# Delta rule: output projection one tile later, V copied by ScalarE, and both diagonal blocks of a head in one PSUM bank

### What is the reference?

```python
def step(S_state, inp):
    q_t, k_t, v_t, g_t, beta_t = inp
    S_state = S_state * jnp.exp(g_t)[..., None, None]
    kv = jnp.einsum('bhkv,bhk->bhv', S_state, k_t)
    delta = (v_t - kv) * beta_t[..., None]
    S_state = S_state + k_t[..., None] * delta[..., None, :]
    o_t = jnp.einsum('bhkv,bhk->bhv', S_state, q_t)
    return (S_state, o_t)
...
of = of * jax.lax.rsqrt(jnp.mean(of * of, axis=-1, keepdims=True) + EPS)
of = of * (1.0 + norm_weight.astype(jnp.float32))
o = of.astype(hidden_states.dtype) * jax.nn.silu(z)
out = o.reshape(b, s, V_DIM) @ W_out.T
```

### What does the change do?

The output projection of tile t - 2 is spread over the four groups of the preparation of tile t (`project`), into bank 5. ACT copies it to `kt`, and the residual, its statistics and the norm follow in levels 1 and 2; the projections of the last two tiles stand behind the loop. ACT copies V in place of DVE. The turning into X and the product Y go by `each`: one set of heads after the other, for each head the LO and the HI block into the same bank, in place of `both`, which alternated between two banks. DVE makes W for the first set of heads after group 2 and for the second after group 3, and PE waits for them one by one.

PE:

```diff
-                    elif piece == 9:
-                        if t == 0:
-                            pe.wait_ge(sem("g_o_in"), 16)
+
+                def project(t, g):
+                    if t == 0 and g == 0:
+                        pe.wait_ge(sem("g_o_in"), 16)
+                    if g == 0:
                         for r in range(2):
                             B.emptied(pe, ("oT", t, r))
-                        o = B.fill(pe, ("out", t), 6)
-                        for k in range(VD_T):
-                            mm = T.matmul(o[:], oT[:, k, :], w_o[:, k, :], start=(k == 0), stop=(k == VD_T - 1))
+                        B.fill(pe, ("out", t), 5)
+                    for k in (2 * g, 2 * g + 1):
+                        mm = T.matmul(m.bank[5][:], oT[:, k, :], w_o[:, k, :], start=(k == 0), stop=(k == VD_T - 1))
+                    if g == NG1 - 1:
                         B.filled(("out", t), mm)
...
+
+                def each(what):
+                    for i in range(8):
+                        for n in range(2):
+                            mm = square(*what, n, i)
+                    return mm
 
...
-                    pe.wait_ge(sem("g_X1T"), 2 * t + 2)
-                    o = [B.fill(pe, ("X", t, q, 0), 4 + q) for q in range(2)]
-                    ends = both(*[(o[q], lambda r, n, i, q=q: W[q][r, i, :], lambda r, n, i: m.ident[r, r]) for q in range(2)])
+                        if t >= 2:
+                            project(t - 2, g)
                     for q in range(2):
-                        B.filled(("X", t, q, 0), ends[q])
+                        pe.wait_ge(sem("g_X1T"), 2 * t + q + 1)
+                        o = B.fill(pe, ("X", t, q, 0), 4 + q)
+                        B.filled(("X", t, q, 0), each((o, lambda r, n, i: W[q][r, i, :], lambda r, n, i: m.ident[r, r])))
                     for lv in range(1, TOP + 1):
                         for q in range(2):
                             B.emptied(pe, ("X", t, q, lv - 1))
-                        o = [B.fill(pe, ("Y", t, q, lv), q) for q in range(2)]
-                        ends = both(*[(o[q], lambda r, n, i, q=q: MT[r, 8 * q + i, r], lambda r, n, i, q=q: X[q][r, i, :]) for q in range(2)])
-                        for q in range(2):
-                            B.filled(("Y", t, q, lv), ends[q])
+                            o = B.fill(pe, ("Y", t, q, lv), q)
+                            B.filled(("Y", t, q, lv), each((o, lambda r, n, i: MT[r, 8 * q + i, r], lambda r, n, i: X[q][r, i, :])))
...
                         for i in range(8):
                             mm = T.matmul(o[LO, i * 64:(i + 1) * 64], Y[q][HI, i, :], xt[HI, 8 * q + i, HI], start=True, stop=True)
                         B.filled(("XO", t, q), mm)
-                    if t:
-                        state(t - 1, 2 * TOP + 1)
+                for g in range(NG1):
+                    project(NT - 2, g)
                 for piece in range(PIECES):
                     state(NT - 1, piece)
+                    if piece == 8:
+                        for g in range(NG1):
+                            project(NT - 1, g)
```

ACT and DVE:

```diff
+                def projected(t):
+                    B.empties(("out", t), nc.scalar.copy(kt, B.read(act, ("out", t))[:]))
+
+                def spread(t):
+                    act.wait_ge(sem("g_mv"), t + 1)
+                    rstd_act(nc, act, chain, rs[:, t:t + 1], mv[:, t, 1:2], m.eps_ln[:], 1.0, sem("g_rs"))
...
+                    if t >= 2:
+                        projected(t - 2)
                     for q in range(2):
                         evacuate(("X", t, q, 0), X[q])
...
+                        if t >= 2 and lv == 1:
+                            spread(t - 2)
...
-                    if t:
-                        state(t - 1, 2 * TOP)
+                    for q in range(2):
+                        o = B.read(act, ("V", t, q))[HI, :].rearrange("p (h l) -> p h l", h=8)
+                        B.empties(("V", t, q), nc.scalar.copy(Y[q][HI], o))
                     if before:
                         before.act(act, DELTA_LAST[t])
                     for q in range(2):
                         o = B.read(act, ("XO", t, q))[LO, :].rearrange("p (h l) -> p h l", h=8)
                         B.empties(("XO", t, q), nc.scalar.copy(XT[t % 2][LO, 8 * q:8 * q + 8, HI], o))
-                    if t:
-                        state(t - 1, 2 * TOP + 1)
+                projected(NT - 2)
                 for piece in range(PIECES):
                     state(NT - 1, piece)
+                    if piece == 0:
+                        spread(NT - 2)
+                    if piece == 8:
+                        projected(NT - 1)
+                spread(NT - 1)
...
-                    elif piece == 9:
-                        o = B.read(dve, ("out", t))
-                        B.empties(("out", t), V.tensor_tensor(m.x[:, t, :], m.x[:, t, :], o[:], ALU.add))
-                        B.emptied(dve, ("out", t))
-                        layer_norm_stats(nc, dve, chain, sem, "g", t, m.x[:, t, :], stat[:], mv[:, t, :])
-                    elif piece == 11:
-                        norm_tail(nc, dve, sem("g_rs"), chain, sem, "g", m.x, t, m.x[:, t, :], mv[:, t, :], rs[:, t:t + 1])
+
+                def residual(t):
+                    B.emptied(dve, ("out", t))
+                    chain.step(V.tensor_tensor(m.x[:, t, :], m.x[:, t, :], kt, ALU.add))
+                    layer_norm_stats(nc, dve, chain, sem, "g", t, m.x[:, t, :], stat[:], mv[:, t, :])
+
+                def normed(t):
+                    norm_tail(nc, dve, sem("g_rs"), chain, sem, "g", m.x, t, m.x[:, t, :], mv[:, t, :], rs[:, t:t + 1])
...
-                    for q in range(2):
-                        dve.wait_ge(sem("g_MTI"), NG1 * t + 2 * q + 2)
-                        for r in (LO, HI):
-                            ins = V.tensor_tensor(W[q][r], MT[r, 8 * q:8 * q + 8, r], over(m.level0T[r, :], 8), ALU.mult)
-                        ins.then_inc(sem("g_X1T"), 1)
+                        if g >= 2:
+                            q = g - 2
+                            dve.wait_ge(sem("g_MTI"), NG1 * t + 2 * q + 2)
+                            for r in (LO, HI):
+                                ins = V.tensor_tensor(W[q][r], MT[r, 8 * q:8 * q + 8, r], over(m.level0T[r, :], 8), ALU.mult)
+                            ins.then_inc(sem("g_X1T"), 1)
...
+                        if t >= 2 and lv == 1:
+                            residual(t - 2)
+                        if t >= 2 and lv == 2:
+                            normed(t - 2)
...
-                    for q in range(2):
-                        if q == 0:
-                            B.read(dve, ("XT", t, 1, TOP))
-                            B.read(dve, ("X", t, 1, TOP))
-                        o = B.read(dve, ("V", t, q))[HI, :].rearrange("p (h l) -> p h l", h=8)
-                        B.empties(("V", t, q), V.tensor_copy(Y[q][HI], o))
-                    if t:
-                        state(t - 1, 2 * TOP)
                     if before:
                         before.dve(dve, DELTA_LAST[t])
-                    if t:
-                        state(t - 1, 2 * TOP + 1)
+                residual(NT - 2)
                 for piece in range(PIECES):
                     state(NT - 1, piece)
+                    if piece == 2:
+                        normed(NT - 2)
+                residual(NT - 1)
+                normed(NT - 1)
```

More of the change, by code:

```diff
@@ L1369, in state @@
                                                                    B.read(act, ("oT", t, r))[:].rearrange("p (k t) -> p k t", k=4)))
-                    elif piece == 10:
-                        act.wait_ge(sem("g_mv"), t + 1)
-                        rstd_act(nc, act, chain, rs[:, t:t + 1], mv[:, t, 1:2], m.eps_ln[:], 1.0, sem("g_rs"))
+                def projected(t):
[3 more added lines that the diff above has]
+                    rstd_act(nc, act, chain, rs[:, t:t + 1], mv[:, t, 1:2], m.eps_ln[:], 1.0, sem("g_rs"))
                 for t in range(NT):
```

### What does the profiler show before the change?

The page is one execution under the profiler, slowest core; times in us unless marked ns, Lnnn a source line. Parts: engine busy times, 40 slices in busy tenths (PEclk is TensorE's granted clock), DMA queues, the critical chain, the costliest instruction groups (busy, mean ns, idle before and its releaser), DMA issues. The chain is left out here.

```text
span 4548.3 us, 84159 instructions
## 1 busy us (share of the span) xinstructions
PE 3624.1 (80%) x33302; PEld 2469.8 (54%) x33462; DVE 2824.8 (62%) x7601; ACT 1433.2 (32%) x3869; POOL 1511.0 (33%) x1460
## 2 busy tenths in 40 slices
PE   6779888888777788797777878887778777887776
PEld 3444477784443377794443367786444356777111
DVE  4653434266876756566778656656778665657565
ACT  3432332224422332233431332222541332222222
POOL 1111201013454422232436332221346242221776
PEclk9889898798888897798889978878889887879555
DMA  3111000133345322244347312243445432244887
GB/s 138 50 68 56 19 2 2 70 142 124 113 149 184 123 73 77 94 153 162 112 127 241 130 43 78 88 151 132 149 120 181 161 95 63 72 156 154 284 286 264
DMA packets 105891, 556.01 MB, mean 122 GB/s; under 512 B 19600, under 2 KB 19984, under 8 KB 97936
## 3 DMA queue, kind: packets, MB, share of 16 engines
q0 software_dynamic: 81920, 402.72, 28.0%
q1 hardware_dynamic: 20976, 143.08, 8.3%
q10 hardware_dynamic: 2592, 4.72, 0.3%
HBM read 541.54 MB, written 8.91 MB: 121 GB/s over the span
## 5 line engine op out<-in xcount | busy, mean ns | idle before, releaser
L1978 POOL DMA_INDIRECT ring<-experts_dram,idx x1024 | 1053.8, 1029 | 1710.8 <-DVE xr L2042 1347.1
L2042 DVE SCALAR_TENSOR_TENSOR xr<-ring,sum_w,xr 128x512 f32<-128x512 f32 x778 | 596.6, 767 | 105.2 <-ACT sum_w L2005 98.3
L2015 DVE CUSTOM_DVE_ANT_0 ring<-ring,ht 128x256 f32<-128x256 f32 x1024 | 480.1, 469 | 204.5 <-DMA ring<-experts_dram,idx 181.5
L686 ACT ACTIVATE s_pre<-bank,s_ncs 128x128 f32<-128x128 f32 x1024 | 286.7, 374 | 315.6 <-PE bank L521 172.4
L2112 PE MATMUL bank<-ring,xT 128*128 128x512 f32 x246 | 242.9, 1092 | 115.7 <-ACT xT L2125 115.5
L1210 PE MATMUL bank<-g_work 64*64 64x64 f32 x9728 | 315.9, 219 | 15.7 <-DVE g_work L1548 15.7
L1210 PEld LDWEIGHTS bank<-g_work 64*64 64x64 f32 x9728 | 304.9, 134 | 26.2 <-DVE g_work L1548 21.5
L1349 ACT COPY g_work<-bank 128x512 f32<-128x512 f32 x288 | 154.6, 589 | 489.0 <-PE bank L1210 489.0
L765 DVE TENSOR_TENSOR s_cv<-s_pre,s_g 128x512 f32<-128x512 f32 x256 | 219.6, 881 | 139.3 <-ACT s_pre L686 139.1
L1548 DVE TENSOR_TENSOR g_work<-bank,level 128x512 f32<-128x512 f32 x160 | 103.0, 686 | 248.0 <-PE bank L1210 248.0
L532 PE MATMUL bank<-s_cv,s_xd 128*32 128x128 f32 x2048 | 121.0, 315 | 128.7 <-DVE s_cv L765 128.5
(11 more groups left out here) (339 smaller groups left out, 7081.6 us busy)
## 6 DMA issues: line engine op xcount, KB each, us to landing
ring<-experts_dram,idx POOLq DMA_INDIRECT x1024, 4.5
slotA<-w_xbc_dram SPq DMA_DIRECT2D x5, 2560.0 KB, 8.8
slotB<-w_z_dram SPq DMA_DIRECT2D x5, 2048.0 KB, 13.3
slotC<-w_o_dram SPq DMA_DIRECT2D x5, 2048.0 KB, 17.7
slotA<-w_qkv_dram SPq DMA_DIRECT2D x4, 2048.0 KB, 9.0
slotB<-w_qkv_dram SPq DMA_DIRECT2D x4, 2048.0 KB, 15.1
slotC<-w_z_dram SPq DMA_DIRECT2D x4, 2048.0 KB, 8.6
slotA<-w_o_dram SPq DMA_DIRECT2D x4, 2048.0 KB, 9.0
```

The lines of the kernel that those rows point to most:

```text
L686: ins = A(lb[:, n % 2, i, :], bank[n % 2][:, i * P:(i + 1) * P], ACT.Exp, bias=ncs[:, t, h:h + 1])
L1978: self.nc.gpsimd.indirect_dma_start(out=self.s.rows[:, n % EBUF, i, :], out_offset=None, in_=self.d["experts"], in_offset=bass.IndirectOff ...
L2015: self.nc.vector.tensor_tensor_reduce(out=down, in0=down, in1=self.m.ht[:, t, :], scale=1.0, scalar=0.0, op0=ALU.mult, op1=ALU.add, accum_ ...
L2042: self.nc.vector.scalar_tensor_tensor(x, self.s.rows[:, n % EBUF, i, DP:], self.s.w[:, n % EBUF, i:i + 1], x, ALU.mult, ALU.add).then_inc( ...
```

### How fast was the old version?

| | |
|---|---|
| median of 3 runs | 4563.18 us (4555.59 to 4565.05) |
| profiled execution | 4550.02 us, span 4548.3 us |
| granted PE clock, mean | 0.841 of full speed |
| PE busy | 3624.1 us, 80% of the span |
| PEld busy | 2469.8 us, 54% |
| DVE busy | 2824.8 us, 62% |
| ACT busy | 1433.2 us, 32% |
| POOL busy | 1511.0 us, 33% |

### What was expected?

PE was taken to bound the level loop, with gains at tile seams. Terms 32 + 15 + 8 - 17 - 7 gave 31 us a batch, some 125 in four: 4435 us, range 4350 to 4520.

### Faster or slower?

Run time went down by 4.0%.

The changed kernel takes 4378.47 us (median of 4 runs, 4367.14 to 4384.91) against 4559.39 us for the kernel before on the same chip: a ratio of 0.9597, 95% interval 0.9574 to 0.962, or 181 us less. Its profiled execution has a span of 4376.1 us and a mean granted PE clock of 0.857 (0.841 before).

What follows compares the result with a forecast made beforehand.

Steps and rivals of the forecast that it cites:

- Halves: Tile start and levels: W, X and Y handed on by halves win 15 us a batch, about 8 more in the levels.
- V by ACT: Tile end: ACT copying V removes PE's 3.29 us idle and the last product's slowing from 2.08 to 3.67 us.
- The projection: Tile end: 7.13 us leave; two projections a batch return in the preparation, 17 us, and one behind the loop, 7.
- the 8.5: Preparation: each moved projection costs 7 us, or 14 at half clock; part fills the wait for W, so 8.5 each.
- The way to slower: Levels and turning: diagonal tiles in one bank run serially, 10 us a tile, 160 in all, near 4595 us; slower 0.12.

### Why was the prediction right, and where its sizes were off?

The main cause of the 181 us is two hand-overs at the seams of a tile, about equal. With W and the products handed on by halves alone the kernel before became 87 us faster (4469.35 us), and with V copied by ACT alone 78 us (4478.57 us). With both, and the projection left at the end of the tile, it took 4393.89 us, 165 us less. Moving the projection added some 15 us. The prediction was 4435 us, 4350 to 4520: faster as measured, and 56 us short. Of these the copy of V makes 34 us and the move of the projection 26; the halves came 5 us lower than forecast.

1. *Halves: 15 us a batch at W and X, 8 in the levels, 92 in all.* Right in mechanism and close in size. Alone they gave 87 us; in the profiled executions preparation and turning took 48 us less (60 forecast) and the levels 28 (32 forecast). PE begins to turn the first set of heads when its half of W is there, and the set that is copied hides behind the set that is multiplied. The levels gain almost only in tile 0 (37.0 to 38.6 us before, 29.9 to 32.5 with halves), where no work of a previous tile filled the waits.

2. *V by ACT: the pause of 3.29 us and the slow last product, less 1.2 for the copies, 3.7 us in each of twelve tiles, 44 in all.* The pause did go, but the count of tiles, the size and the reason were off. Alone the copy gave 78 us. V and the last product took 47 us less. The next preparations took 19 less, which the forecast had put at nothing, keeping them at half clock: without the pause the granted clock was 1.00 at the start of one and 0.78 over a stretch that had 0.50 before. Some 15 more lie outside the loops, and which wait that was is open. In the changed kernel the copy is worth only 43 us. The reason given, that DVE had waited for the projection, was the smaller part. DVE did wait 7.34 us for it, but with the projection gone and V back on DVE the pause was still 3.39 us, as the copy stands behind an expert step. In the first batch, which has no expert step there, XO came 2.52 us after V in the kernel before, against 5.37 later: the long pause stood in nine tiles, not twelve.

3. *The projection: 7.13 us out of each of three tiles, but 8.5 back in each of two preparations and 7 behind the loop: about 3 us a batch lost.* The step that failed is the 8.5. Take the kernel with both hand-overs and the projection left at the end, and move the projection: the levels took 90 us less (775.4 to 684.9, 86 forecast) and the time outside the loops 27 more (28 forecast), but preparation and turning of the two tiles that carry a projection only 3.6 us more each (183.8 against 154.9 us in eight tiles). Left out of the forecast were 14 us more at V and the last product, which now had no projection in front of them, and 5 in the other preparations. The projection pays part of its own way: its products bring the granted clock from 0.50 to 1.00 behind the first group, and a group then takes 3.9 us with a quarter of the projection, where one of the kernel before took 3.7 without. As a block behind the groups it left them at half clock, and those tiles took 2.4 us more there, though the total was not told apart. So the move, forecast as a small loss, came out as a small gain, at the edge of what was measured.

4. *The way to slower, blocks of one bank running one after the other.* It did not come: at the full clock 64 records took 2.03 to 2.09 us with one bank and 2.08 with two. The Trainium skill (PSUM — Partial Sum Buffer, section "PSUM bank collisions raise a hardware error") cites the rule that different column tiles may write disjoint partitions of the same bank at once. The trace agrees, for blocks that differ in rows and columns both.

### What carries over to other kernels?

Where an engine waits for a set that another engine prepares in two halves, look first at whether it could start on one half; that paid 87 us here, and moving the projection some 15. A short copy that stands between two products belongs on the engine that has nothing else in its order at that moment; the wait that it takes away was worth more here than its length, as the clock fell in it. Price work that moves into a slow-clock stretch by what it does to that stretch: alone, in a trace, before and after.

### What did the runs show of the hardware?

A busy PE did not mean a full clock. In the preparation before the change PE was busy 13.88 of 14.40 us and stayed at 0.50 (1.2 GHz). With both hand-overs changed and the projection left at the end, the same products began straight behind XO, and the clock fell while PE was busy without a break (us, busy PE, PEld, DVE, ACT, POOL, granted PE clock, DMA share, GB/s):

```profile
1752.50:1756.20 3.70, 3.70 (x29) 3.01 (x31) 3.56 (x13) 2.58 (x10) 2.20 (x3) 0.89 0.33 96
1756.20:1759.90 3.70, 3.70 (x21) 2.81 (x21) 3.49 (x12) 1.13 (x6) 3.13 (x3) 0.50 0.85 256
```

In the changed kernel the products of the projection, on all 128 rows, took it to 1.00 (2.4 GHz), and it stayed there for the remaining 11.6 us of groups and projection. The Trainium skill (TensorE: Matmul & The Clock Gate, section "What's actually happening") ties the clock to how busy the engine has lately been. The trace agrees at the pause: V at 2.08 us for 32 records, 3.29 us idle, XO at 3.67 for 32. In the preparation the measurement differs, as far as busy is read from the share of time.
